# A macaron block on Trainium2: x first on one queue, masks spread last, late rows normalised by GpSimd, orders searched anew

**Trace summary.** How to read it: one execution, slowest core, us unless ns; L and a number is a source line. 1 busy time by engine, 2 the same in 40 slices (tenths; PEclk the granted TensorE clock), 3 DMA queues, 4 the chain that set the end, 5 groups by cost and what they waited for, 6 DMA issues and landing times.

```text
span 210.2 us, 6295 instructions; the slowest of 8 cores (208.0 to 210.2 us)
## 1 busy us (share of the span) xinstructions
PE 198.7 (95%) x2450; PEld 134.7 (64%) x2450; DVE 167.1 (80%) x397; ACT 138.4 (66%) x292; POOL 58.5 (28%) x118
## 2 busy tenths in 40 slices
PE   7399987999999999999999999999999999999994
PEld 2176877867966566554465545655565566799993
DVE  1695689717999799999999999999999950457582
ACT  2181753366128687879885899789798899733860
POOL 7372565245621041100301030120306012403600
PEclk9859999999999999999999999999999999999999
DMA  5998000000000061210000000000000000001012
GB/s 108 314 211 192 8 5 0 0 0 2 3 0 3 3 168 55 93 63 3 3 0 3 0 6 3 0 3 3 0 3 0 3 5 3 2 3 50 0 53 103
DMA packets 6341, 7.76 MB, mean 37 GB/s; under 512 B 1768, under 2 KB 3912, under 8 KB 6312
## 3 DMA queue, kind: packets, MB, share of 16 engines
q1 hardware_dynamic: 5592, 6.04, 10.8%
q10 hardware_dynamic: 720, 1.31, 1.8%
HBM read 5.10 MB, written 2.04 MB: 34 GB/s over the span
## 4 chain that ended last, share of the span: by engine, by line
PE 77%; DVE 12%; issue 3%; DMA 3%; ACT 2%; POOL 1%; DVEq 0%; ACTq 0%
PE banks L1216 27%; PE banks L1425 14%; PE banks L1379 11%; PE banks L1328 9%; DVE maxima L1166 5%; PE banks L1248 4%; PE banks L1436 3%; DMA x<-x_in 3%; PE banks L1295 3%; PE banks L1402 2%; DVE h_sb L1126 2%; PE banks L1351 1%; ACT probs L1009 1%; PE banks L1390 1%; DVE maxima_own L1166 1%
## 5 line engine op out<-in xcount | busy, mean ns | idle before, releaser
L1009 ACT ACTIVATE probs<-banks 128x512 f32<-128x512 f32 (+1 forms) x160 | 78.9, 569 | 10.9 <-PE banks L1248 7.7
L1166 DVE TENSOR_REDUCE maxima<-banks 128x1 f32<-128x512 f32 (+3 forms) x128 | 66.9, 581 | 3.2 <-PE banks L1248 2.3
L1216 PE MATMUL banks<-x_hi,w_hi 128*128 128x512 f32 (+1 forms) x120 | 42.3, 373 | 0.6 <-DVE x_lo L1107 0.6
L1216 PE MATMUL banks<-x_lo,w_hi 128*128 128x512 f32 (+1 forms) x120 | 39.7, 353 | 0.3 <-issue 0.3
L1425 PE MATMUL banks<-probs,v_aug 128*32 128x256 f32 (+3 forms) x576 | 38.4, 385 | 0.0
L1379 PE MATMUL banks<-k_rows,q_rows 30*128 30x512 bf16 (+3 forms) x192 | 34.7, 328 | 0.2
L1379 PE MATMUL banks<-q_rows,k_rows 30*128 30x256 bf16 (+3 forms) x288 | 34.7, 273 | 0.0
L889 POOL TENSOR_TENSOR h_lo<-h_sb,h_hi 128x512 fp32r<-128x512 f32 (+1 forms) x24 | 27.3, 1152 | 24.3 <-ACT h_hi L966 24.3
L1248 PE MATMUL banks<-edges,steps 32*128 32x32 bf16 (+1 forms) x704 | 26.9, 180 | 0.3 <-issue 0.3
L1166 DVE TENSOR_REDUCE maxima_own<-banks 128x1 f32<-128x256 f32 (+2 forms) x64 | 26.9, 481 | 0.1
L1216 PEld LDWEIGHTS banks<-x_hi,w_hi 128*128 128x128 f32 x120 | 23.3, 194 | 5.1 <-issue 1.6
(11 more groups left out here) (98 smaller groups left out, 252.7 us busy)
## 6 DMA issues: line engine op xcount, KB each, us to landing
rows_dram<-qk_parts SPq DMA_DIRECT2D x6, 144.0 KB, 2.6
x<-x_in SPq DMA_DIRECT2D x3, 256.0 KB, 6.2
w_f<-w_up ACTq DMA_DIRECT2D x3, 256.0 KB, 8.5
w_f<-w_gate SPq DMA_DIRECT2D x3, 256.0 KB, 6.9
out<-x SPq DMA_DIRECT2D x3, 256.0 KB, 2.4
w_f<-w_down SPq DMA_DIRECT2D x2, 256.0 KB, 4.6
q_rows<-rows_dram SPq DMA_DIRECT2D x4, 128.0 KB
k_rows<-rows_dram SPq DMA_DIRECT2D x4, 128.0 KB
```

Source lines behind the costliest of these rows:

```text
L1009: nc.scalar.activation(probs[:, unit % PROBS, j, 0:n], bank(("S", a, u, j))[:, 0:n], ACT.Exp).then_inc(exp_done, 1)
L1166: last = nc.vector.tensor_reduce(to, bank(("MX", a, u, j))[:, o:o + n], AX_X, ALU.max)
L1216: op = nc.tensor.matmul(to, stationary, moving, start=(first and k == 0), stop=(last and k == len(ops) - 1))
```

**Timings so far.**

| | before |
|---|---|
| time, median of 3 (lowest to highest) | 212.11 us (211.62 to 212.44) |
| time of the profiled execution | 211.96 us |
| span of its slowest core | 210.2 us |
| TensorE busy | 198.7 us (95%) |
| VectorE busy | 167.1 us (80%) |
| ScalarE busy | 138.4 us (66%) |
| GpSimd busy | 58.5 us (28%) |

**Computes.**

```python
x = x + 0.5 * ffn(layernorm(x))      # 0.5 * W_down(silu(W_gate n) * (W_up n)), int32 weights / 127, hidden 768
x = x + attention(layernorm(x))      # 16 heads, q and k of width 3, v of width 16, causal
x = x + 0.5 * ffn(layernorm(x))

# attention
q3, k3 = x @ wq, x @ wk              # (b, t, 16, 3)
v = x @ wv
scores = (q3 @ k3^T) * scale + (q3 . dir)[:, None] * (k3 . dir)[None, :]
scores = where(causal, scores, -inf)
out = softmax(scores) @ v @ wo
```

**Patch.** Both first pairs of tiles of x go on SyncE's queue, ahead of its weights; ScalarE's queue no longer carries any of them, and it loads its activation table before it issues its transfers. The third pair of x goes to ScalarE's queue. The six transfers that spread the mask tables to the other partitions are issued last on SyncE's queue rather than fourth. The rows of norms 4, 5 and 6 (eight tiles) are normalised by GpSimd, not VectorE. The first burst of dummy products has 14 instead of 16. The planner's costs are changed, and the orders of all engines are searched anew with them.

```diff
-MASKING = 240.0
+MASKING = 115.0
+LATE_NORM = 4
-WARMING = (16, 4)
+WARMING = (14, 4)
...
-FETCH = {("x", 0): "LW", ("x", 1): "LA", **{key: "LW" if n % 2 == 0 else "LA" for n, key in enumerate(WEIGHTS)},
-         ("x", 2): "LW", ("x", 3): "LW"}
+FETCH = {("x", 0): "LW", ("x", 1): "LW", **{key: "LA" if n % 2 else "LW" for n, key in enumerate(WEIGHTS)},
+         ("x", 2): "LA", ("x", 3): "LW"}
...
 ORDER = {
     "tensor": (
-        "WU XT*4 WU G U G*3 U FS U BR U G*2 U*2 D*3 XT D*5 XT D*4 G*3 U G U G XT*2 U QK G U*3 RR*2 D*2 MX*4 "
+        "WU XT*4 WU G*3 U*3 FS G BR U G*2 U XT D U D XT D*10 G U G*4 U XT*2 U QK U*2 G U RR*2 D*2 MX*2 MXK "
...
     "gpsimd": (
-        "TR RS FILL PK LOW RS HL*6 RS HL*2 Q3 HL*4 RS MP*2 Q3 MP*6 RS MP HL MP HL MP HL*2 MP HL RS HL RS HL*6"
+        "RS FILL PK RS HL*6 TR RS HL*2 Q3 HL*4 LOW RS MP*2 Q3 MP*6 RS NO*4 MP*2 HL MP HL MP HL*2 RS NO*2 HL*2 "
+        "RS NO*2 HL*6"
     ),
     "sync": (
-        "LW*3 TD LW*5 LS SV*6 LD*8 OUT*5"
+        "LW*10 SV*6 LD*8 OUT*5"
     ),
...
-    issued, fetched = {"scalar": 740.0, "sync": 740.0}, 0
+    issued, fetched = {"scalar": 2040.0, "sync": 740.0}, 0
+    add("scalar", ("LA", "table"), 1300)
     for key, by in FETCH.items():
...
-    add("scalar", ("LA", "table"), 1300)
-    add("sync", ("LS", 0), 10300, lag=5000)
+    add("sync", ("LW", "small"), 10300, lag=5000)
+    add("sync", ("LW", "masks"), 3600, after=[("TR",)], lag=3000)
...
         for i in range(tiles):
-            add("vector", ("NO", l, i), 323,
+            add("gpsimd" if l >= LATE_NORM else "vector", ("NO", l, i), 700 if l >= LATE_NORM else 323,
...
         @block.gpsimd
+                elif kind == "NO":
+
+                    l, i = k
+                    pool.wait_ge(rstd_done, l + 1)
+                    pool.wait_ge(xt_done, XT0[l - 1])
+                    nc.gpsimd.tensor_scalar(xn[l % 2][:, i, :], x[:, TILES[l][0] + i, :],
+                                            mv[:, l % 2, i, 0:1], rstd[:, l % 2, i:i + 1],
+                                            ALU.subtract, ALU.mult).then_inc(late_xn_done, 1)
```

More of the change, by code:

```diff
@@ L212 @@
     ROW_SHARE, NEXT_ROWS = 30 / 128, 7.0
+    PORT = ("NO", "ID", "FOLD")
     MODES = {"S": "rows", "MX": "rows", "SK": "rows", "MXK": "rows", "PV": "cols"}
@@ L245, in run @@
         at = {engine: 0 for engine in order}
-        others = [engine for engine in order if engine != "tensor"]
+        others = ("sync", "scalar", "gpsimd", "vector")
         while any(at[engine] < len(order[engine]) for engine in order):
@@ L254, in run @@
                         did = True
-            if at["tensor"] < len(order["tensor"]):
-                key = order["tensor"][at["tensor"]]
-                assert self.on_tensor(key), key
+            first = at["tensor"]
+            while at["tensor"] < len(order["tensor"]) and self.on_tensor(order["tensor"][at["tensor"]], at["tensor"] == first):
                 at["tensor"] += 1
+            assert at["tensor"] > first or first == len(order["tensor"]), order["tensor"][first]
         self.end = max(self.ready_at.values())
@@ L278, in elsewhere @@
             return False
-        if key[0] == "NO":
+        if engine == "vector" and key[0] in self.PORT:
             for begun, ended in self.pool_busy[:-4:-1]:
@@ L303, in worked, with on_tensor @@
         return at
-    def on_tensor(self, key):
+    def on_tensor(self, key, first):
         mode = self.MODES.get(key[0], "full")
@@ L311, in on_tensor @@
         banks = sorted(range(BANKS), key=self.bank_free.__getitem__)[:self.banks[key]]
-        at = max([at, self.earliest(key)] + [self.bank_free[b] for b in banks])
-        if at == math.inf:
+        at = max(at, self.earliest(key))
+        emptied = max([self.bank_free[b] for b in banks], default=0.0)
+        if max(at, emptied) == math.inf or emptied > at and not first:
             return False
+        at = max(at, emptied)
         self.taken[key] = banks
@@ L343, in plan @@
         issued[engine] += 475.0
-        fetched += (2 if key[0] == "x" else 1) * 131072
-        add(engine, (by, *key), 475, lag=2200.0 + fetched / 290.0 - issued[engine])
-    add("scalar", ("LA", "table"), 1300)
-    add("sync", ("LS", 0), 10300, lag=5000)
+        fetched += 4 * P * CHUNK
+        add(engine, (by, *key), 475, lag=2500.0 + fetched / 265.0 - issued[engine])
+    add("sync", ("LW", "small"), 10300, lag=5000)
+    add("sync", ("LW", "masks"), 3600, after=[("TR",)], lag=3000)
     add("vector", ("WM",), 1100)
@@ L365, in plan @@
     add("gpsimd", ("TR",), 4000)
-    add("sync", ("TD",), 1500, after=[("TR",)], lag=2600)
-    add("vector", ("FOLD",), 2200, after=[("LS", 0), ("ID",), ("HM", 0, MH - 1)])
+    add("vector", ("FOLD",), 2200, after=[("LW", "small"), ("ID",), ("HM", 0, MH - 1)])
     for l in range(NLN):
@@ L447, in plan @@
                 add("sync", ("LD", c, g, of_k), 750,
-                    after=[("SV", c, n, of_k) for n in range(PARTS)] + [("LS", 0)], lag=2700)
+                    after=[("SV", c, n, of_k) for n in range(PARTS)] + [("LW", "small")], lag=2700)
         for h in range(2):
@@ L463, in plan @@
                 if masks:
-                    add("tensor", ("MXK", a, u, j), MASKING, after=[("MX", a, u, j), ("TD",)])
+                    add("tensor", ("MXK", a, u, j), MASKING, after=[("MX", a, u, j), ("LW", "masks")])
                 add("vector", ("MR", a, u, j), 65 * len(pieces) + 1.04 * columns(pieces),
@@ L480, in plan @@
                 if masks:
-                    add("tensor", ("SK", a, u, j), MASKING, after=[("S", a, u, j), ("TD",)])
+                    add("tensor", ("SK", a, u, j), MASKING, after=[("S", a, u, j), ("LW", "masks")])
                 add("scalar", ("EX", a, u, j), (1330 if n == j == 0 else 64) + 0.84 * columns(pieces),
@@ L627, in macaron @@
             "gate_done", "up_done", "act_done", "gated", "h_done", "hhi_done", "hlo_done", "y_done", "res_done")
-        last_low = sem("last_low")
+        last_low, late_xn_done = sems("last_low", "late_xn_done")
         qk_ready, qk_first, qk_rest_done, qk_second, qk_third = sems(
@@ L748, in _ @@
             for kind, *k in order["sync"]:
-                if kind == "LW":
+                if kind == "LW" and k[0] not in ("small", "masks"):
                     fetch(sp, *k)
-                elif kind == "LS":
+                elif kind == "LW" and k[0] == "small":
                     sp.dma_start(dirs[:, :], head_dirs.rearrange("h d -> (h d)").rearrange("(o n) -> o n", o=1)
@@ L770, in _ @@
                     sp.dma_start(beyond, fill.broadcast_to([2, 2 * TPC, P])).then_inc(rows_filled, 16)
-                elif kind == "TD":
+                elif kind == "LW":
                     sp.wait_ge(masks_done, 6)
@@ L1087, in _ @@
                     if l >= 2:
-                        dve.wait_ge(xn_done, X0[l - 1])
+                        dve.wait_ge(xn_done, X0[min(l - 1, LATE_NORM)])
+                    if l - 2 >= LATE_NORM:
+                        dve.wait_ge(late_xn_done, X0[l - 1] - X0[LATE_NORM])
                     for i in range(cols_of(l) // P):
@@ L1293, in emit @@
                     for i in range(*turn(l, s)):
-                        pe.wait_ge(xn_done, X0[l] + i + 1)
+                        if l < LATE_NORM:
+                            pe.wait_ge(xn_done, X0[l] + i + 1)
+                        else:
+                            pe.wait_ge(late_xn_done, X0[l] - X0[LATE_NORM] + i + 1)
                         last = nc.tensor.transpose(bank(("XT", l, kc, s))[:, i * P:(i + 1) * P], xn[l % 2][:, i, kc * P:(kc + 1) * P],
```

**After the run.** Slower: a run takes 0.92% more time than it did.

The changed kernel takes 213.9 us (median of 24 runs), the kernel before 211.95 us (median of 24, in the same rounds): ratio 1.0092, 95% interval 1.0071 to 1.0112. It is slower, and outside the forecast range.

The account below looks back on a forecast made before the run. Bound by TensorE waiting for x until the first product, then by TensorE itself: 212.1 - 1.3 (x) - 0.3 (clock) - 0.4 (weights' queue) - 0.2 (orders) = 209.9 us, range 207.6 to 212.2.

Parts of the forecast that it names:

- frees 3.4 us of VectorE: Late norms: eight rows' normalising moved to GpSimd frees 3.4 us of VectorE; neither that nor added latency should count, TensorE being full.
- a gain of 0.2 us: Stretch where TensorE is full: the new orders can't shorten it by much, counted as 0.2 us.
- x landing sooner: Start, up to the first transposes: x there at about 5.0 us instead of 6.64, 1.6 us at most, 1.3 us counted.
- the clock: Between 10 and 20 us: about 6.2 us at 1.2 GHz loses 3.1 us of work; 0.3 us gain counted.
- the weights' queue: Stages up to 50 us, where TensorE has gaps: spreading the masks last frees this queue, for perhaps 0.4 us.
- barely shortens: TensorE's idle stretch ahead of the half clock: hardly shorter, as two warming products go too; 0.3 us counted.
- The strongest way to the other side: Start: weights come too late, gap moves ahead of the products, half clock lasts 2 us longer: 213.6 us; slower given 0.13.

**Why the prediction was wrong.**

The prediction was 209.9 us against 212.1 us, 1% faster; measured was 0.9% slower.

In what follows the seven layer norms are counted from 0; norms 4, 5 and 6 are those of the second feed-forward, and "behind norm 3" is the stretch from norm 3's transposes to the end, 144.35 us in the kernel before and 146.83 us in the changed one (means of the cores). Of these 2.5 us, normalising by GpSimd makes 1.3 us and the newly searched orders 1.2 us; the two are nearly equal in the changed kernel. The first is called the main one because by itself, in the kernel before, it makes 1.7 us and a loss as large as the whole change's.

**The main cause: the normalising of eight late tiles by GpSimd.** The prediction said that moving it frees 3.4 us of VectorE and that its added latency (for two late ranges, where in fact three were moved) does not count, since TensorE is full in that stretch. This is the step that failed. On GpSimd a tile took 1.22 us where VectorE took 0.41 us, and the transposes of that very tile are TensorE's next work: TensorE stood 0.82 us for a tile of norm 4, 0.56 us for one of norm 6, and 0.24 us for a GpSimd subtraction queued behind it. A TensorE that is full before the change is no cushion for a longer latency of its own input. With only this step added to the kernel before, the time rose by 0.97% (0.80% to 1.14%); with only this step taken out of the changed kernel, the stretch behind norm 3 fell by 1.26 us of the 2.5 us lost there, and the ratio from 1.0092 to 1.0062 (with intervals that overlap). With the old order the waits at the late transposes cost 1.7 us from start to start and next to nothing came back for the freed time of VectorE. With the new order they cost 2.3 us, and TensorE's score products came 1.1 us closer together; that this is VectorE's freed time is likely and not shown. I had 0.42 us for a tile on VectorE and put no price at all on GpSimd. The line in the diff for the planner, the Python routine that replays the orders with estimated costs, had 700 ns; the measured 1.22 us would have made the four tiles of norm 4 last 4.9 us.

The Trainium skill, in "GPSIMD Engine Reference", section "Engine selection", advises VectorE for elementwise work, with GpSimd about twice as slow for two inputs and "roughly line-rate" for one. The advice holds here; the size does not: this operation reads one tensor, and it took 3.0 times as long on GpSimd (1.224 against 0.409 us). The measurement decides.

**The second cause: the orders searched anew.** The prediction gave them a gain of 0.2 us. Behind norm 3 they cost 1.2 us: with the norms on VectorE in both, that stretch took 145.57 us in the new order and 144.40 us in the old one. Keeping the new order only up to norm 4 gave 144.86 us, so 0.5 us of the 1.2 us lie ahead of norm 4 and 0.7 us behind it. TensorE does not idle more for it (0.81 us of gaps from 64 to 200 us on a core followed, 0.95 us in the old order); it is busy longer (141.1 against 140.1 us behind norm 3, mean of the cores). The traces show with what: summed from each product's start to the next one's (means of the cores), the mask products behind norm 3 take 21.4 us in the new order and 19.0 us in the old one, the score products 21.8 and 23.1 us, and all the rest together 0.3 us less. So the masks' new places in the order cost 2.5 us, and the score products give 1.3 us of it back.

Why the search chose these places is argued, not shown by a run. The change lowered the planner's price of a mask task from 240 to 115 ns, and a task is four mask products for one head. Whether 115 ns is too low the traces do not say: four mask products that followed each other took 0.12 us (old order) and 0.17 us (new order) in the median on a core followed, from the first one's start to the next instruction's. The 178 and 184 ns that they list for a single mask product (before and after) are no price for a task, as such products overlap. But the ranking hangs on this price: replayed through the kernel's own planner, the new order is ahead of the old one by about 0.8 us at 115 ns a task and behind by 0.6 us at 180 ns (a value that no trace gives for a task; it stands here only to show this). The other price is plainly too low: a norm tile on GpSimd stood at 700 ns and took 1224 ns. With 1223 ns in its place and the mask price left alone, the changed plan ends at 201.1 us, behind the old order's 200.8 us.

```
planner's end in us, mask task at          115 ns   180 ns
old order behind norm 3, norms on VectorE  200.8    201.3
new order, norms on VectorE                199.9    201.9
new order, norms on GpSimd at 700 ns       198.6    200.8
new order, norms on GpSimd at 1223 ns      201.1    203.2
```

**The start.** The prediction gave 1.3 us for x landing sooner. The bytes did come first, but only half of them sooner: on a core that I followed, the statistics of the first half began at 4.0 us and those of the second at 6.3 us, where with x's halves on two queues all four tiles followed each other from 4.6 us on. Besides, VectorE's order has the maximum over two weight pieces ahead of the normalising, and the first piece now landed at about 8.4 us, so that on this core the normalising began at 9.7 us where GpSimd's 1/sqrt was there at 9.0 us. The first transposes came 1.0 us later, not 1.3 us sooner. The order behind them won this back: norm 2's transposes were 0.9 us sooner than before and norm 3's 0.35 us. By itself (the changed program up to norm 3, the old order from there on) the start made a ratio of 1.001 (0.999 to 1.003), nothing where 2.0 us had been forecast for the start, the clock and the weights' queue together (the 0.4 us for the masks spread last were not tried by themselves). Putting x back on two queues moved the first transposes 0.9 us forward on the mean and left the time unchanged. In its profiled execution the two cores that ended last began their transposes at 10.0 and 10.4 us, later than the mean of 9.5, and the cores lost 0.4 us on the mean behind TensorE's last product.

"DMA: Bandwidth & Descriptors" of the Trainium skill, section "Issuing engines are not separate DMA queues", says that transfers issued by several engines run on the same 16 DMA engines and interleave. By that rule the weights issued on the other queue from 1.6 us on would run between the packets of x's second half, which fits its late arrival. The trace agrees in part: on the core followed, SyncE's queue had moved 0.47 MB by 4.0 us (x's first two pairs are 0.52 MB) and ScalarE's 0.02 MB, and from there to 6.4 us, when the second half was being read, they moved 0.25 and 0.21 MB. The last of x thus shared the DMA engines with weights of both queues; no run here tells which of them held it up. Nor did the one queue keep the engines as full at first: 0.49 MB by 4.0 us on both queues, against 0.60 MB with x's halves on two.

**The clock.** The prediction read 6.2 us at 1.2 GHz from the slowest core and hoped for 0.3 us. It missed that only some cores had it. In the profiled execution of the kernel before, four of the eight cores had a granted clock of 1.00 from 10 to 15 us; of the changed kernel none had. Over 14 executions of the kernel before the mean granted clock was 0.994, over 24 of the changed kernel 0.989, over 10 with the changed start alone 0.990. Ahead of it TensorE had idled between the warming products and the first transposes: 0.9 to 1.7 us on those four cores of the kernel before, 1.9 to 4.0 us on its other four (granted clock 0.50 to 0.69 from 10 to 15 us), and 2.7 to 4.6 us on all eight of the changed kernel (0.50 to 0.66). The length of that idle stretch alone does not settle it: one core of the kernel before with the late norms moved, and one of the changed kernel with x on two queues, idled 3.2 us and still had 1.00 from 10 to 15 us. The prediction's "barely shortens" was wrong in its sign: the idle stretch grew. In the executions with the changed start alone the mean core ended 0.25 us earlier than before (208.85 against 209.10 us) and the slowest one not at all (210.04 against 209.99 us).

The strongest way to the other side, as the prediction had it, was 213.6 us, close to the 213.9 us measured. That is luck: its mechanism (weights too late, the half clock 2 us longer) is ruled out as the cause by the run that kept only the changed start, which took 1.001 times the time before.

**What to carry to other kernels.**

Work moved from a busy engine to an idle one is priced by its latency wherever the next step of the full engine waits for it: compare the duration of one piece on the new engine, times the pieces in a row, with the slack between the producer and its reader, and not the engines' busy shares. Before orders are searched with a cost table, check each price that the search leans on against the median of that instruction in a trace; here the planner saw a gain of 1.1% over the old order (198.6 against 200.8 us), with a norm tile on GpSimd at 700 ns where the trace shows 1224 ns, and the chip a loss of 0.9%. Compare like with like: a planner's task of several overlapping products is not priced by the listed duration of one of them. Where a wait's gap looks smaller than the loss that it makes, measure from start to start. When the slowest of eight cores is timed, read the start of all eight: what the profile shows of the slowest one may be true of only half of them.

**What was not expected of the hardware.**

- GpSimd took 1.22 us for a 128x256 fp32 subtract and multiply that takes VectorE 0.41 us, and nearly the same on each of the eight tiles (1218 to 1227 ns). A subtraction of two fp32 tensors of the same 128x256 size takes 0.74 us on the same engine (1.29 us at 128x512), so this one-input form with two scalars per partition was slower than the two-input one.
- How soon x arrives differs by core within one execution: in the kernel before, the statistics began at 4.2 us on core 6 and at 6.7 us on core 5, with the same program.
- With one queue, the statistics of x's first half began at 3.86 us on the slowest core and those of its second half at 7.97 us, though both transfers were issued between 0.73 and 1.59 us.
